# Row sums of squares: from VectorE's reduction to ScalarE's accumulator output

### What does this kernel compute?

```python
var = jnp.mean(core * core, axis=-1, keepdims=True)
normed = core * jax.lax.rsqrt(var + EPS) * norm_w * jax.nn.silu(zr)
return jnp.einsum('bsv,hv->bsh', normed.reshape(Bs, Ss, VAL_DIM), W_out)
```

### Which lines change?

The square of a quarter becomes four ScalarE instructions of 128 columns, one for each chunk and head. Each also gives the sum of its row through the accumulator output, straight into a column of `SC`. VectorE's `red` is removed from its list at four places in each pass, and its semaphore with it: `tv` waits for the squares, and the squares wait until `tv` has read the `SC` buffer that they write. The places of all other instructions stay.

```diff
-    def red(w, q):
-        if not inside(w):
-            return
-        n = 4 * w + q
-        dv.wait_ge(s["sq"], n + 1)
-        dv.wait_ge(s["tv"], n - 1)
-        v.tensor_reduce(m.SC[n % 2][:], m.JS[:], AXIS.X, ALU.add).then_inc(s["red"], 1)
-
...
             cvk(u + 1, 0, 2)
-            red(u - 1, 0)
             oacc(u - 2, 3)
...
             oacc(u - 1, 0)
-            red(u - 1, 1)
             r_(u - 1, 5)
...
             oacc(u - 1, 1)
-            red(u - 1, 2)
             state(u - 1, 6)
...
             v10(u)
-            red(u - 1, 3)
             seed(u - 1, 3)
...
         ac.wait_ge(s["core"], 2 * n + 2)
-        ac.wait_ge(s["red"], n)
-        a.activation(m.JS[:], m.CO[:, n % 2], ACT.Square).then_inc(s["sq"], 1)
+        ac.wait_ge(s["sq"], n)
+        ac.wait_ge(s["tv"], n - 1)
+        for u in range(4):
+            ins = a.activation(m.JS[:, u, :], m.CO[:, n % 2, u, :], ACT.Square, accum_out=m.SC[n % 2][:, u:u + 1])
+        ins.then_inc(s["sq"], 1)
...
-        po.wait_ge(s["red"], n + 1)
+        po.wait_ge(s["sq"], n + 1)
```

### What did one profiled run look like?

The page is one execution under the profiler, slowest core; times in us unless marked ns, Lnnn a source line. Parts: engine busy times, 40 slices in busy tenths (PEclk is TensorE's granted clock), DMA queues, the critical chain, the costliest instruction groups (busy, mean ns, idle before and its releaser), DMA issues. The chain is left out here.

```text
span 4435.0 us, 92749 instructions
## 1 busy us (share of the span) xinstructions
PE 4248.4 (96%) x30644; PEld 3224.3 (73%) x30644; DVE 3452.4 (78%) x7803; ACT 2661.7 (60%) x5876; POOL 3045.7 (69%) x8989
## 2 busy tenths in 40 slices
PE   4799999999999999999999999999999999998798
PEld 2577777777777777777777777777777777776465
DVE  6688887888888887888878887888878887886454
ACT  3466666666666666666666666666666666665211
POOL 1677777777777777777777777777777777775221
PEclk7899999999999999999999999999999999999899
DMA  4222222222222222222222222222222222221200
GB/s 133 60 57 57 70 61 64 61 58 69 61 67 57 70 62 63 61 67 71 60 68 56 70 62 67 57 67 71 60 69 55 70 62 67 57 58 31 68 15 24
DMA packets 592255, 275.21 MB, mean 62 GB/s; under 512 B 464416, under 2 KB 548896, under 8 KB 582560
## 3 DMA queue, kind: packets, MB, share of 16 engines
q1 hardware_dynamic: 591056, 266.66, 24.3%
q0 software_dynamic: 720, 2.62, 0.3%
HBM read 221.87 MB, written 47.30 MB: 61 GB/s over the span
## 5 line engine op out<-in xcount | busy, mean ns | idle before, releaser
L718 DVE SCALAR_TENSOR_TENSOR CV<-pp,CW,CV 128x1023 f32<-128x1023 f32 (+2 forms) x768 | 978.4, 1274 | 29.7 <-ACT CV L1080 24.8
L343 PE MATMUL pp<-A,W 128*128 128x512 f32 x2048 | 952.3, 598 | 23.7 <-DVE CV L718 18.4
L1377 POOL TENSOR_TENSOR UL<-UL,TM 128x126 f32<-128x126 f32 (+22 forms) x1984 | 736.8, 371 | 155.4
L1374 POOL TENSOR_TENSOR TM<-UL,XL 128x126 f32<-128x126 f32 (+22 forms) x1984 | 704.4, 355 | 201.5 <-issue 75.5
L838 DVE SCALAR_TENSOR_TENSOR St<-St,TAB,kv 128x128 f32<-128x128 f32 x1024 | 309.2, 343 | 424.6 <-PE kv L491 423.8
L343 PEld LDWEIGHTS pp<-A,W 128*128 128x128 f32 x2048 | 378.6, 193 | 349.8 <-issue 334.1
L1187 ACT ACTIVATE VS<-qa,EB 128x128 f32<-128x128 f32 x1024 | 319.1, 362 | 522.5 <-PE qa L482 522.5
L535 PE MATMUL emit<-Wo,NTr 128*128 128x256 f32 x2048 | 498.8, 387 | 1.2 <-ACT NTr L1220 1.2
L514 PE MATMUL emit<-Wz,A 128*128 128x256 f32 x2048 | 486.6, 381 | 1.2 <-DVE A L889 1.2
L1080 ACT ACTIVATE CV<-pp,CW 128x1024 f32<-128x1024 f32 x256 | 285.5, 1115 | 247.5 <-PE pp L343 247.5
L482 PEld LDWEIGHTS qa<-R,N 128*128 128x128 f32 x2048 | 293.1, 191 | 168.9 <-issue 90.5
(11 more groups left out here) (235 smaller groups left out, 8842.2 us busy)
## 6 DMA issues: line engine op xcount, KB each, us to landing
GB<-gcd SPq DMA_DIRECT2D x64, 1024.0 KB, 4.8
W<-wqkv SPq DMA_DIRECT2D x256, 128.0 KB, 3.5
XL<-xb SPq DMA_DIRECT2D x128, 256.0 KB, 3.9
UL<-c_u SPq DMA_DIRECT2D x64, 256.0 KB, 3.1
xb<-X SPq DMA_DIRECT2D x512, 32.0 KB, 2.0
Wz<-wz SPq DMA_DIRECT2D x64, 256.0 KB, 3.1
ub<-UL SPq DMA_DIRECT2D x128, 128.0 KB, 3.1
N<-ub SPq DMA_DIRECT2D x256, 64.0 KB, 2.3
```

The costliest lines, as they stand in the source:

```text
L343: ins = t.matmul(bk.pp[:, 512 * h:512 * h + 512], m.W[:, c, k, :], m.xnT[:, w // KH % 2, c, 512 * h:512 * h + 512], start=c == 0, stop=c == 1)
L718: v.scalar_tensor_tensor(m.CV[:, t, d:S], bk.pp[:, 0:S - d], m.CW[:, w % KH, t, 3 - d:4 - d], m.CV[:, t, d:S], ALU.mult, ALU.add).then_inc ...
L1374: gp.tensor_tensor(m.TM[:, 0:a, 0:b], m.UL[:, 0:a, k:k + 1].to_broadcast([128, a, b]), m.XL[:, k, k + 1:32].unsqueeze(1).to_broadcast([128 ...
L1377: gp.tensor_tensor(m.UL[:, 0:a, k + 1:32], m.UL[:, 0:a, k + 1:32], m.TM[:, 0:a, 0:b], ALU.subtract).then_inc(s["sub"], 1)
```

### How long did it take before?

| what | before |
|---|---|
| median of 3 runs | 4436.75 us (4434.67 to 4437.2) |
| the profiled execution | 4436.81 us, span 4435.0 us |
| TensorE matmuls, busy | 4248.4 us (96%) |
| VectorE, busy | 3452.4 us (78%) |
| ScalarE, busy | 2661.7 us (60%) |
| GpSimd, busy | 3045.7 us (69%) |
| mean granted clock of TensorE | 0.984 |

### What was predicted before the run?

TensorE, its matmuls busy 96% of the span, was taken to bound the kernel; about 100 us lost to ScalarE's delay less 32 us given back made about 70 us slower: 4505 us, range 4425 to 4590 us.

### Did it help?

The edit cost 1.7% of the run time.

| | before | after |
|---|---|---|
| median, with a further run of before | 4435.71 us (4433.57 to 4437.2, 4 runs) | 4511.48 us (4507.73 to 4514.23, 4 runs) |
| span of the profiled execution | 4435.0 us | 4507.7 us |
| mean granted clock of TensorE | 0.984 | 0.984 |

The kernel became 1.71% slower: ratio 1.0171, 95% interval 1.0153 to 1.0188. TensorE's clock is the same in both.

The account below looks back on a forecast made before the run.

Parts of the forecast that it names:

- ScalarE's delay of QE: Behind each quarter's squares ScalarE comes about 1.1 us later; in the third quarter QE, which TensorE awaits, stands behind them.
- ScalarE's part: ScalarE's longer squares delay TensorE by 1.6 us a pass, about 100 us over 64 passes.
- a gain of 32 us: VectorE's and GpSimd's earlier results close some of TensorE's remaining waits: 0.5 us a pass given back, 32 us.
- in full at the third quarter: TensorE already waits 0.34 us for QE there, so the 1.1 us land on its path in full.
- in part at the first: QE has 0.6 us of slack before its matmul at the first quarter, so about 0.5 us land.
- nothing at the second and last: ScalarE's 1.75 us idle behind the last quarter's squares takes the delay up; for the second quarter nothing is counted.
- The price of a square: A 128-column ScalarE square with its sum takes an estimated 0.4 us, four 1.6 us, making ScalarE about 1.1 us later.
- The slack at the first quarter: QE ends at 2055.07, its matmul starts at 2055.69: 0.6 us of slack, so about 0.5 us land.

### Why was the prediction right in sum, and where it was not?

The forecast was 4505 us, slower; measured were 4511.48 us. The direction was right for the reason given, ScalarE's delay of QE. That the sum came out close was luck: ScalarE's part was forecast at about 100 us and measured 53.6, a gain of 32 us did not come, and a loss of 22 us that nobody forecast took up the rest.

**Main cause.** ScalarE's four squares with accumulator output take 1.17 us in its list where one square took 0.52 us, and they stand ahead of QE, the ScalarE result that TensorE's next matmuls wait for. With this part alone, and VectorE's row sums kept, the kernel took 4488.89 us: 53.6 of the 75.8 us. TensorE's wait for QE behind the third quarter's squares grew from 0.34 to 0.99 us. With the third quarter's squares alone moved behind QE and VN (the next of ScalarE's results in the recurrence) the kernel took 4453.35 us, 58 us less than the whole change: the wait went, and the collision told below went with it.

**The mechanism, by quarter.** The forecast said: in full at the third quarter, in part at the first, nothing at the second and last. So it was: +0.65 and +0.25 us a pass at the third and first, and nothing net around the second, where an interval that grew by 0.19 us is followed by one that shrank by 0.19 us. At the last ScalarE still idles 0.83 us.

**The price of a square, mis-sized.** The forecast took 0.4 us for a square with its sum, 1.6 us for four, 1.1 us more than now. Measured: a square of 0.298 us followed by a read of 0.189 us, the pair every 0.29 us because they overlap, so 0.65 us more. Four squares without reads took 0.80 us and cost 14.0 us in all; the reads bring the rest. The Trainium skill, "ScalarE: Activation LUTs", section "What ACT_TABLE_LOAD costs", gives an ACTIVATE with immediate operands 186 ns and 0.833 ns a column, with 93 ns of overlap. An estimate from these figures for 128 columns is 293 ns, and one every 200 ns; the trace agrees for the squares without sums (298 ns; four took 0.80 us).

**The slack at the first quarter, mis-read.** The forecast counted 0.6 us of slack, from the end of QE to the start of the matmuls, and so 0.5 us of loss out of 1.1. With ScalarE 0.65 us late, 0.6 us of slack would have left a loss of 0.05 us; 0.25 us were lost, so only about 0.4 us were taken up. The weights of these matmuls are loaded ahead of them: the load stood at 2055.47, 0.40 us behind QE's end, and the first matmul 0.22 us later. In the kernel after, this load waits until 0.11 us behind QE's end (2091.96 and 2092.07), and the matmul follows 0.03 us behind it. So the delay is felt at the load already. That the two 0.4 agree so closely is in part chance, and how far slack ahead of a matmul reaches in general was not tested.

**What failed: the gain from VectorE and GpSimd.** The forecast gave back 0.5 us a pass, 32 us, for the earlier results. There was none. With the row sums left out and the single square kept, the kernel took 4433.86 us, ratio 0.9996 (0.9987 to 1.0005): VectorE's 2.7 us a pass were not on the path. Most passes took 62.28 us in place of 62.31; seven took 63.13 us or more, as a small VectorE instruction there met GpSimd, in the way told next.

**What the forecast did not have: a collision.** The other 22 us of the loss came with both parts together and with neither alone. GpSimd, no longer waiting for row sums, reaches its large multiplication earlier against VectorE's list, and VectorE's `lm` (a step of the feed-forward weights' table lookup, which the change does not touch) starts 0.53 us behind it rather than just ahead. `lm` takes 1.52 us in place of 0.35, a convolution step comes later, and TensorE's next projection waits for it: 0.38 us a pass. With `lm` placed three instructions earlier most passes took 63.21 us in place of 63.54, which is this piece; the total fell only by 11.8 us, to 4499.70 us, because other instructions of VectorE met GpSimd in single passes, one of which lasted 69.76 us. With the squares of the third and first quarter both out of QE's way, many passes took 62.23 us, less than the 62.31 us of before, and yet the kernel took 4500.69 us, since in 37 passes a VectorE instruction of 8 columns, `RK`, was held for about 2.3 us (1.8 in one of them) in place of 0.135, and just these took over 63 us. Which instruction is hit depends on times of a few tenths of a microsecond. That no collision would remain if every such instruction stood clear of GpSimd was not tried.

### What carries over to other kernels?

Work moved from an engine with slack to one whose list feeds the bottleneck is paid at the places where it stands in front of a critical operand: price each place by the idle time behind it, and look at the weight load ahead of a matmul, which here came 0.22 us earlier, when you count slack. An accumulator output was not free here: each was one more ScalarE instruction of 0.19 us, and a square with its sum came every 0.29 us in place of 0.20. In a kernel whose order is tuned by hand, removing a wait on a third engine also moves it in time, so look at what its long instructions will then meet.

### What did the runs show of the hardware?

In these traces VectorE's TENSOR_SCALAR from SBUF to SBUF was held while GpSimd ran a TENSOR_TENSOR on 1024 columns that started first: 128x270 took 1.52 us in place of 0.35, and 128x8 took 2.29 us in place of 0.135, each ending about when a GpSimd instruction ended. When VectorE's instruction started first, by 0.08 us, it kept its 0.35 us, and GpSimd's took 2.03 us in place of 1.89. A SCALAR_TENSOR_TENSOR with one operand in PSUM, the convolution step, was not held: it started 0.19 us behind GpSimd's multiplication and took its usual 1.28 us. Nor was a STREAM_TRANSPOSE, which reads and writes SBUF alone; in the kernel before:

```profile
2022.48 1.90 POOL L1409 TENSOR_TENSOR V<-V,RK 128x1024 f32<-128x1024 f32 x1
...
2023.15 0.70 DVE L785 STREAM_TRANSPOSE VL<-N 32x512 f32<-32x512 f32 x1
```

It took the same 0.70 us as where GpSimd ran no such instruction. The Trainium skill, "GPSIMD Engine Reference", section "1. Specifications", says that GpSimd's SBUF interfaces are shared with VectorE, with contention for VectorE instructions in a 2-port mode or with two SBUF inputs. The trace agrees as far as it goes: some VectorE instructions were held, 2.29 us in place of 0.135 for 128x8, and others were not. In which mode an instruction ran the trace does not tell, and no run here shows what becomes of one with two SBUF inputs.
